# W2's split gathered in the Q stage, the absolute sums of w_proj in the O stage

### Which function is being tuned?

```python
# L0_attn on z = layernorm(x), then L0_ffn on layernorm(x + attn)
q, k, v = (heads(W, b) for W, b in ((Wq, bq), (Wk, bk), (Wv, bv)))   # z @ W + b
qn, kn = (elu(t) / norm(elu(t), axis=-1) for t in (q, k))
ctx = einsum('bhsd,bhde->bhse', qn, einsum('bhsd,bhse->bhde', kn, v)) / sqrt(HD)
attn = _layernorm(ctx @ Wo + bo + z, g1, be1)
x = x + _layernorm(gelu(attn @ W1 + b1) @ W2 + b2 + attn, g2, be2)

def _bitlinear(x, w_latent):                   # w_fc 4096x1024, w_proj 1024x4096
    scale = clip(mean(abs(w_latent), axis=1, keepdims=True), 1e-05, None)
    tern = clip(round(w_latent / scale), -1.0, 1.0)
    return x @ (tern * scale).T
h = _bitlinear(z2, w_fc) + gate * (z2 @ v.T @ fast_b.T @ u.T)        # z2 = layernorm(x)
return x + _bitlinear(maximum(h, 0.0) ** 2, w_proj)
```

### What does the change do?

In Q each tile splits two slabs of W2, through two staging buffers, where it split one through one; in O none is split. The absolute sums of w_proj are taken in O, two before and two after the copy of the attention's high part, in place of Q. The scales are made in O's last tile in place of tile 1; the store of the scales goes out at the start of the first W2 stage (k = 1), and the load of the row at the start of its second half (k = 2), in place of O's tiles 3 and 6.

```diff
-    SLABS.append(("w2", _s, NT + _s))
+    SLABS.append(("w2", _s, NT + _s // 2))
 def slab_buf(n):
-    return n % 2 if n < N_LOOP1 else 0
+    return n % 2
...
+        WST2 = [R(8192), R(15360)]
+        def stage_buf(n):
+            return (WST if n < N_LOOP1 else WST2)[slab_buf(n)]
...
@@ prog_sync, next_slab
-                elif N_LOOP1 <= n < len(SLABS) - 1:
-                    load_slab(n + 1)
+                elif N_LOOP1 <= n < len(SLABS) - 2:
+                    load_slab(n + 2)
@@ prog_sync, Q
             sy.wait_ge(kv_mm, NT)
-            load_pj_stats(0)
-            load_pj_stats(1)
+            load_slab(N_LOOP1 + 1)
             for s in range(NT):
                 slabs_of(NT + s)
-                for m in range(4 * s + 2, 4 * s + 6):
-                    if m < 64:
-                        load_pj_stats(m)
@@ prog_sync, O
+            sy.wait_ge(ws_split, len(SLABS))
+            load_pj_stats(0)
+            load_pj_stats(1)
             for s in range(NT):
-                slabs_of(2 * NT + s)
+                for m in range(4 * s + 2, 4 * s + 6):
+                    if m < 64:
+                        load_pj_stats(m)
...
-                if s == 3:
-                    sy.wait_ge(spj_ok, 1)
-                    sy.dma_start(out=scr_d..., in_=thr_pj, ...)
-                if s == 6:
-                    sy.wait_ge(scr_out, 16)
-                    sy.dma_start(out=SCROW, in_=scr_d...partition_broadcast(128))
@@ prog_sync, the stages
             for k, (kind, g, h, ns) in enumerate(STAGES):
+                if k == 1:
+                    sy.wait_ge(spj_ok, 1)
+                    sy.dma_start(out=scr_d..., in_=thr_pj, ...)
+                if k == 2:
+                    sy.wait_ge(scr_out, 16)
+                    sy.dma_start(out=SCROW, in_=scr_d...partition_broadcast(128))
@@ prog_act, Q
-                pj_abs(4 * s)
                 norm_heads(NT + s)
-                pj_abs(4 * s + 1)
...
-                pj_abs(4 * s + 2)
-                pj_abs(4 * s + 3)
@@ prog_act, O
-                slabs_of(2 * NT + s)
                 t_lo(NT + 1 + s - 2, (s - 2) % NT)
+                pj_abs(4 * s)
+                pj_abs(4 * s + 1)
                 a.wait_ge(a_ok, s + 1)
                 a.wait_ge(tr_lo, NT + s)
                 a.copy(QHL[s % 2][:, 0:1024], PO[s % 2]).then_inc(a_hi, 1)
+                pj_abs(4 * s + 2)
+                pj_abs(4 * s + 3)
@@ prog_dve, O
-                slabs_of(2 * NT + s)
...
-                if s == 1:
+                if s == NT - 1:
                     v.wait_ge(ps_abs, 64)
```

More of the change, by code:

```diff
@@ L314, in load_slab @@
                     src = w2_d[i * 128:(i + 1) * 128, :]
-                sy.dma_start(out=WST[slab_buf(n)], in_=src).then_inc(ws_in[slab_buf(n)], 16)
+                sy.dma_start(out=stage_buf(n), in_=src).then_inc(ws_in[slab_buf(n)], 16)
             def store_slab(n):
@@ L441, in prog_sync @@
                                  ).then_inc(xo_in[s % 2], 16)
-                if s == 3:
-                    sy.wait_ge(spj_ok, 1)
-                    sy.dma_start(out=scr_d.rearrange("(j p) -> j p", p=128).transpose([1, 0]),
-                                 in_=thr_pj, allow_slow_non_contiguous=True).then_inc(scr_out, 16)
-                if s == 6:
-                    sy.wait_ge(scr_out, 16)
-                    sy.dma_start(out=SCROW, in_=scr_d.unsqueeze(0).partition_broadcast(128)
-                                 ).then_inc(scr_in, 16)
                 if s == 12:
@@ L487, in prog_sync @@
             for k, (kind, g, h, ns) in enumerate(STAGES):
+                if k == 1:
+                    sy.wait_ge(spj_ok, 1)
+                    sy.dma_start(out=scr_d.rearrange("(j p) -> j p", p=128).transpose([1, 0]),
+                                 in_=thr_pj, allow_slow_non_contiguous=True).then_inc(scr_out, 16)
+                if k == 2:
+                    sy.wait_ge(scr_out, 16)
+                    sy.dma_start(out=SCROW, in_=scr_d.unsqueeze(0).partition_broadcast(128)
+                                 ).then_inc(scr_in, 16)
                 for i in range(ns):
@@ L874, in slab_hi @@
                     dst = WOUT[o % 2][:, 0:1024]
-                a.copy(dst, WST[slab_buf(n)]).then_inc(ws_hi, 1)
+                a.copy(dst, stage_buf(n)).then_inc(ws_hi, 1)
             def slabs_of(tile):
@@ L1081, in slab_lo @@
                     dh, dl = WOUT[o % 2][:, 0:1024], WOUT[o % 2][:, 1024:2048]
-                v.tensor_tensor(dl, WST[slab_buf(n)], dh, ALU.subtract).then_inc(ws_split, 1)
+                v.tensor_tensor(dl, stage_buf(n), dh, ALU.subtract).then_inc(ws_split, 1)
             def slabs_of(tile):
```

### Where does the old version spend its time?

The page is one execution under the profiler, slowest core; times in us unless marked ns, Lnnn a source line. Parts: engine busy times, 40 slices in busy tenths (PEclk is TensorE's granted clock), DMA queues, the critical chain, the costliest instruction groups (busy, mean ns, idle before and its releaser), DMA issues.

```text
span 3164.7 us, 39840 instructions; the slowest of 8 cores (3120.4 to 3164.7 us)
## 1 busy us (share of the span) xinstructions
PE 3057.5 (97%) x14599; PEld 1433.8 (45%) x14882; DVE 1203.7 (38%) x1798; ACT 704.9 (22%) x1060; POOL 175.1 (6%) x244
## 2 busy tenths in 40 slices
PE   5999989988899999999999999999999999999998
PEld 2454544444454444444444444444444444444443
DVE  5555455577766444421162121106212200631311
ACT  4333245532255211110041011003101100320310
POOL 0000000011100000100010000001000000100000
PEclk9999998899999999999999999999999999999999
DMA  7655376687777886543253332335333333432322
GB/s 201 173 153 160 110 190 138 154 182 175 210 242 237 220 238 177 156 129 120 94 144 104 115 117 100 116 100 142 109 110 123 101 104 113 136 113 89 109 89 83
DMA packets 252878, 449.21 MB, mean 142 GB/s; under 512 B 124288, under 2 KB 140800, under 8 KB 252688
## 3 DMA queue, kind: packets, MB, share of 16 engines
q1 hardware_dynamic: 237600, 396.17, 44.0%
q0 software_dynamic: 14592, 50.34, 5.1%
q10 hardware_dynamic: 496, 0.15, 0.0%
HBM read 353.78 MB, written 76.55 MB: 136 GB/s over the span
## 4 chain that ended last, share of the span: by engine, by line
PE 88%; DMA 5%; DVE 3%; issue 2%; ACT 1%; SPq 1%; another core or an unknown queue 0%; POOL 0%; DVEq 0%; ACTq 0%; POOLq 0%
PE ps L715 20%; PE ps L571 15%; PE ps L722 14%; PE ps L762 7%; PE ps L761 7%; PE ps L760 7%; PE ps L766 7%; PE ps L765 6%; DMA R<-w 2%; DMA R<-wpj 1%; PE ps L580 1%; PE ps L725 1%; PE ps L660 1%; PE ps L834 0%; PE ps L835 0%
## 5 line engine op out<-in xcount | busy, mean ns | idle before, releaser
L715 PE MATMUL ps<-T,R 128*128 128x512 bf16 x3005 | 668.4, 380 | 4.9 <-ACT R L998 1.2
L571 PE MATMUL ps<-H,T 128*128 128x512 bf16 x2162 | 477.2, 381 | 3.1 <-issue 0.4
L715 PEld LDWEIGHTS ps<-T,R 128*128 128x128 bf16 x3072 | 299.7, 98 | 356.7 <-issue 5.4
L722 PE MATMUL ps<-T,R 128*128 128x512 bf16 x2007 | 455.4, 379 | 2.3
L760 PE MATMUL ps<-R,H 128*128 128x512 bf16 x999 | 378.6, 379 | 3.4 <-ACT R L998 1.7
L762 PE MATMUL ps<-R,H 128*128 128x512 bf16 x1004 | 380.5, 379 | 1.2
L761 PE MATMUL ps<-R,H 128*128 128x512 bf16 x1001 | 379.4, 379 | 1.4 <-issue 0.2
L766 PE MATMUL ps<-R,H 128*128 128x512 bf16 x952 | 360.8, 379 | 2.1 <-issue 0.5
L765 PE MATMUL ps<-R,H 128*128 128x512 bf16 x927 | 351.3, 379 | 0.4
L571 PEld LDWEIGHTS ps<-H,T 128*128 128x128 bf16 x2208 | 216.2, 98 | 256.5 <-issue 5.1
L1416 DVE CAST H<-R 128x512 bf16<-128x512 f32 x256 | 109.3, 427 | 528.8 <-ACT R L1013 344.8
(11 more groups left out here) (141 smaller groups left out, 2258.9 us busy)
## 6 DMA issues: line engine op xcount, KB each, us to landing
R<-w1s SPq DMA_DIRECT2D x128, 512.0 KB, 3.6
R<-w2s SPq DMA_DIRECT2D x128, 512.0 KB, 3.3
R<-fcs SPq DMA_DIRECT2D x128, 288.0 KB, 2.8
R<-pjs SPq DMA_DIRECT2D x64, 512.0 KB, 3.3
R<-x SPq DMA_DIRECT2D x32, 512.0 KB, 6.1
R<-w1t SPq DMA_DIRECT2D x32, 512.0 KB, 6.0
w1s<-R SPq DMA_DIRECT2D x32, 512.0 KB, 4.5
R<-w SPq DMA_DIRECT2D x32, 512.0 KB, 5.8
```

Of the source, the lines that this page charges most:

```text
L571: ins = t.matmul(bank(b), T4[:, l, k, ts], wslab(w, k)[:, cols], start=(pi == 0 and k == 0), stop=(pi == 2 and k == ND - 1))
L715: ins = t.matmul(bank(b), slot[:, o:o + 128], T4[:, l, c, gcols], start=(pi == 0 and c == 0), stop=(pi == 2 and c == ND - 1))
L722: t.matmul(bank(b), slot[:, c * 128:(c + 1) * 128], T4[:, l, c, gcols], start=(l == 0 and c == 0), stop=False)
```

### How fast was the old version?

| | |
|---|---|
| time, median of 3 (lowest, highest) | 3144.42 us (3131.21, 3156.34) |
| profiled execution, its time | 3166.2 us |
| its span on the slowest core (core 6) | 3164.7 us |
| spans of the cores | 3120.4 (core 3) to 3164.7 us |
| mean granted clock | 0.980 (core 6), 0.992 (core 3) |
| PE busy | 3057.5 us (97%), 14599 matmuls |
| DVE, ACT, POOL busy | 1203.7 (38%), 704.9 (22%), 175.1 us (6%) |

### What was predicted before the run?

TensorE was taken to bound the kernel where the change acts. 18 us gained in O plus 2 at W1's start minus 7 returned in W2 gave 13, from 3144 to 3131 us, between 3106 and 3152.

### Did it help?

Faster: a run takes 0.58% less time than it did.

The changed kernel took 3134.76 us (median of 20 executions), the kernel before, timed beside it, 3156.24 us; the ratio is 0.9942 (95% interval 0.9923 to 0.9962), 18 us of 3144. The profiled execution took 3129.4 us; its cores span 3113.9 to 3127.9 us, where the kernel before had 3120.4 to 3164.7.

A forecast was written before the change was run, and what follows sets the result against it.

The forecast's parts named there:

- Q will last as long as now.: In Q: TensorE, busy 24.82 of 25 us, stays the bound; the second slab adds one 1.22 us VectorE subtract per tile.
- The store's move out of O gives 18 us, 7 come back in W2.: O loses 13.2 us of TensorE idle time plus lower-clock costs, 18 us in all; 5 to 8 return as W2 wait.
- The start of W1 gives 2 us.: At W1's start: the last slab's split no longer stands ahead of the first w_fc load, worth perhaps 2 us.
- The clock in Q stays.: In Q: clock, 0.81 on core 6 and 1.00 on core 3, taken as unchanged; risen everywhere, near 3105 us.
- The strongest way to slower: Second subtract makes VectorE limit Q, store stalls W2 in full: 33 us more, 3177 us; slower by over 1%: 0.05.

### Why the prediction came out

The forecast was 3131 us, 13 less than before; measured were 18 less by the ratio. That the size came near is in good part luck. On core 6, where the terms were read, O, W1 and the first W2 stage together became 13.6 us shorter, but on cores that had no 0.81 clock in Q before only 5. The rest lies, as far as the runs show it, mostly in Q, for which the forecast had no term.

**Main cause.** The change gains mostly by ending long waits of TensorE in Q on the latest cores. In the kernel before, ScalarE took w_proj's absolute sums in Q, the loop that makes the queries. Each sum waited, in program order, for a piece of w_proj loaded into one of two small buffers; a piece behind other loads held up ScalarE's work for Q, and with it TensorE, most on pairs of neighbouring cores, and the latest core sets the time. With the sums kept in Q and only the loads of their pieces taken away, the kernel before went to 0.9932 of its time (0.9899 to 0.9966), about what the whole change gives (0.9942). On one chip 36 of 117 cores before and 1 of 64 after ended past 3135 us; the median time went from 3151.9 to 3131.3 us, the mean of all cores from 3132.4 to 3121.3. One late pair was profiled, in the kernel before with only the store of the scales moved: it ended 18 us after the mean of the other six cores, and 10 and 14 of these arose in Q, where TensorE waited 17.5 and 20.5 us against 7 to 12. That the wait and not the traffic of the pieces is the cost is argued: taking the loads away ends both. For the wait speaks that the changed kernel moves as much in Q as the one before (169 against 164 GB/s in one stretch of core 3) and has lost the late pairs too.

**"Q will last as long as now."** Right in the number on a core that is not late (207.2 us before, 207.0 after), but not in the reason, and this is the step that failed: it was read from busy times, and busy time does not show a wait in program order. Q without sums and with one slab of W2 per tile takes 196.6 us, so both kernels wait for some ten us there: before for pieces of w_proj, after for slabs of W2 (128 rows each, split on the chip), of which the first new one goes out behind eight loads of Wo and holds ScalarE up by 15.4 us on core 6. TensorE waits 6 to 14 us in Q on the cores of the changed kernel, 8 to 12 on the cores that were not late before. Why no pair of the changed kernel waits as long as the late pairs did is not shown.

**"The store's move out of O gives 18 us, 7 come back in W2."** O's part was seen rightly: 12.8 us on cores that had no 0.81 clock in Q, 18.7 on core 6 (199.5 to 180.8), where it was read. The x block that held VectorE up went out 0.7 us ahead of the store, not behind it, but with only the store moved TensorE's waits in O fell from 7 to 17 us on each core to at most 3. The return was too small by 3 to 5: W2 grew by 10.2 us, and by 11.6 with only the store moved. So the kernel with only the store moved came to 0.9997 of the time before (0.9951 to 1.0044), and the whole change with the store put back in O still had 0.9922. The store is a cost wherever it stands (without it the changed kernel's mean span was 12 us shorter), and its move was not the gain.

**"The start of W1 gives 2 us."** W1, with its wait at w_fc's first transposes, became 2.5 us shorter (192.9 to 190.4).

**"The clock in Q stays."** The forecast kept 0.81 in Q, and put the time near 3105 us if Q ran at full clock everywhere. Core 6 had 0.81 through most of Q in the profiled execution before; after, no core had it, and the time was still 3129.4 us. The full clock thus did not give what the forecast allowed for it. Timed side by side later, the kernel before showed such a clock on 3 of 120 cores and gained as much from the change. On another chip 22 of its 64 cores showed it, and 8 of 56 of the kernel with the sums in O and one slab per tile; the changed kernel, on 184 cores of two series, none. It was not timed beside these. Whether the change keeps this clock away is open.

**The strongest way to slower**, a Q limited by VectorE and W2 stalled in full: VectorE rose to 19.26 of 25 us in a stretch in which TensorE was busy for 24.89, and W2's stall came. What would have made it slower was not foreseen: the sums moved into an O that still splits slabs took 1.0105 of the time (1.0054 to 1.0157), O going from 181 to 228 us. That the slabs left O is what made room for the sums.

### What carries over to other kernels?

Work that nobody needs soon, on an engine that feeds TensorE and waiting for its own loads, belongs in a stage where that engine may stand still: here ScalarE's waits for these pieces came to 31.6 us in O on core 6 and held TensorE up by nothing. What takes its place has to be priced for waits too: the second slab's loads cost Q the ten us that the sums had cost. Judge such a move by the waits on the most delayed core, not by busy shares on one profiled core. Price a stall that is only moved at its new place too, and look at what shares the queue there.

### What did the runs show of the hardware?

A store of 4 KB, eight 4-byte numbers from each of 128 partitions, took 25.7 us to land in O (core 6 before) and 18.8 in W2 (core 7 after); the quickest core had 12.7 and 10.9. Without it the page counts 1040 packets under 512 bytes less. An x block issued 0.7 us ahead of it held VectorE up to 719.57 us, 22 us after its issue. The Trainium skill, "DMA: Bandwidth & Descriptors", section Specifications, gives 512 bytes as the least transfer for full rate; that transfers of 4 bytes are dear agrees, and the 7 to 12 us that it costs a stage here are from these runs.

Cores 0, 1, 6 and 7 of the profiled execution before had a granted clock of 0.81 for 161 to 162 us of Q, between the two levels of 1.2 and 2.4 GHz, while cores 2 to 5 with the same work had 1.00. It cost them some 30 us of Q (235.5 to 237.2 us against 207.2). The Trainium skill, "TensorE: Matmul & The Clock Gate", Part 1, tells of a current limiter that takes a whole die to 13/16 of 2.4 GHz and holds it there while the load lasts. The level agrees; here it took two cores of each die, and it ended at 624 to 626 us while the matmuls went on.

In the kernel before, cores ended late in neighbouring pairs (0 and 1, 2 and 3, ...), mostly at mean clocks of 0.986 to 0.990: in one execution 3152 and 3158 us for cores 4 and 5, 3118 to 3129 for the rest. What makes a pair late together was not measured.
